# A three-block decoder layer: its prologue moved into the self-attention, and the softmax divide moved to GpSimd

## The chip, the cores and the metric

One core of a Trainium2 chip runs the kernel in one launch. The time is device microseconds (us) of that launch. Engines are called PE (TensorE; PEld is its weight load), DVE (VectorE), ACT (ScalarE), POOL (GpSimd) and SP (SyncE, which only issues DMAs here). DMAs bring data from HBM.

## The reference, cut to what matters

The input x is 128 sequences of 64 rows of 128 values. Three blocks follow each other, each with a residual and a layer norm: causal self-attention with 16 heads of width 8, cross-attention to a context, and an expert layer. Only the first block and what is prepared ahead of the blocks is touched:

```python
def sn_dense(x, W, u, sigma_param):
    v = W @ u;  v = v / norm(v)
    u2 = W.T @ v;  u2 = u2 / norm(u2)
    sigma = einsum('c,cd,d->', v, W, u2)
    return x @ (sigma_param[0] / sigma * W)
qkv = sn_dense(batch, W_qkv, u_qkv, sigma_qkv)        # split into q, k, v; 16 heads of 8
att = where(causal == 0, big_neg, einsum('bhqd,bhkd->bhqk', q, k) * hd ** -0.5)
x = einsum('bhqk,bhkd->bhqd', softmax(att), v)
x = sn_dense(x, W_proj, u_proj, sigma_proj)           # then x = layernorm(input + x)
```

The later blocks use products of weight pairs that do not depend on x: for each of 16 heads of the cross-attention a 128x128 product of Wq with Wk (`fold_a`) and of Wv with Wout (`fold_b`), and 16 such products for the keys of the expert layer (`fold_g`). They are 48 "folds", each a product over 64 rows.

## The kernel before, in words

The work is tiled in 64 pairs of sequences (128 rows of x). Each engine has its own program, and semaphores tie them together. There are three parts, and an engine starts one only when all have ended the one ahead.

**Prologue** (lines 120 to 286). SP loads the self-attention's weights and vectors, then the factors of the folds (six loads of 512 KB, line 151), the gains and the last rows. POOL makes constants, raises the four norms to a power (line 191) and clears the two expert buffers `rows` (line 193). DVE works out the spectral norms and scales `w_self` by them in three instructions (lines 225, 227 and 229). The factor that they need goes through a PE product (line 285), which stands behind the first twelve fold products (line 278). DVE and ACT copy the folds out of PSUM, and DVE builds `kv_gb` (line 243).

**Self-attention** (`self_attention`). `steps(body)` writes out a software pipeline: in step s an engine works on pairs s plus or minus a fixed distance, in the order in which the inner `step(s)` calls its stages. A pair passes: q and k products (line 432, two matmuls) and v products (line 437, two matmuls of the pair two before), called the **qkv group** here, all into bank 0 of PSUM; ACT copies q (486), spreads k into head blocks (494, four instructions) and v (512, two); PE writes the causal mask and the scores (398, 403); DVE takes the maximum (568) and subtracts it (584); ACT takes the exponential (522); PE transposes (416); ACT copies the transposes (478); PE multiplies with v (452) and with ones (458, which gives the sums of the softmax); DVE inverts the sums (606, 128x128) and multiplies (613); PE projects (390); DVE adds the residual (577) and takes moments (593, 600); POOL makes scale and shift (540 to 546); ACT writes the normed row (501).

The next qkv group waits for all readers of bank 0:

```python
wait(pe, q_copied, m.t if m.real() else PAIRS)
wait(pe, k_spread, 4 * (m.t if m.real() else PAIRS))
wait(pe, v_spread, 2 * n.t)
if m.real():
    pe.wait_ge(qt_loaded[m.slot], 16 * (m.turn + 1))
```

SP loads x three times for each pair, each into two buffers, in one queue: `xqk_t` (366), `x_t` (373, two DMAs, behind `wait(sp, v_spread, 2 * (n.t - 1))`) and `x_row` (379). The load of `xqk_t` for a later pair stands in SP's queue behind the `x_t` and `x_row` loads of the step ahead.

**Cross-attention and experts** (`cross_attention_and_experts`): not touched.

Of the kernel before, what the change touches and what calls it, by code (L numbers as in the profile page):

```python
# [57 lines left out]
def decoder_layer(nc, x, xT, ctx_in, mask, w_attn, u_attn, sig_qkv, sig_proj,  # L58
                  gains, wq_t, wk_t, wv_t, wout, ffn_wq, keys_t, w_in_last, w_out_last, table, out):
    with ExitStack() as stack:  # L60
# [50 lines left out]
        fold_done = sem("fold_done")  # L111
        fold_a_copied = sem("fold_a_copied")
        fold_copied = sem("fold_copied")
        mask_in = sem("mask_in")
        mask_ready = sem("mask_ready")


        with ExitStack() as prep:
            def prep_sb(name, shape, dt=F32):
                return prep.enter_context(nc.sbuf_tensor(name, shape, dt))  # L120

            factors = prep_sb("factors", [P, 6, 8, DIM])
            rows_i = prep_sb("rows_i", [P, KEYS], mybir.dt.int32)
            mask_u8 = prep_sb("mask_u8", [P, SEQ], U8)
            u_self = prep_sb("u_self", [P, 4 * DIM])
            wu = prep_sb("wu", [P, 4 * DIM])
            a_self = prep_sb("a_self", [P, 2])
            row_self = prep_sb("row_self", [1, 4 * DIM])
            row_sq = prep_sb("row_sq", [1, 4 * DIM])
            norms = prep_sb("norms", [1, 4])  # L130
            norms_p = prep_sb("norms_p", [1, 4])
            powers = prep_sb("powers", [1, 4])
            sigmas = prep_sb("sigmas", [1, 2])
            c_row = prep_sb("c_row", [1, 2])
            c_all = prep_sb("c_all", [P, 2])

            block = prep.enter_context(nc.Block())

            def fold_ps(n):

                return bank[:, 2 + 2 * n:4 + 2 * n, 0:2 * DIM].rearrange("p e (c d) -> p e c d", c=2)

            @block.sync
            def _(sp):
                sp.dma_start(w_self[:, :], w_attn).then_inc(self_in, 16)
                sp.dma_start(u_self[:, :], u_attn.partition_broadcast(P)).then_inc(self_in, 16)
                sp.dma_start(sigmas[:, 0:1], sig_qkv.rearrange("(a n) -> a n", a=1)).then_inc(self_in, 16)
                sp.dma_start(sigmas[:, 1:2], sig_proj.rearrange("(a n) -> a n", a=1)).then_inc(self_in, 16)
                sp.dma_start(mask_u8[:, :], mask).then_inc(mask_in, 16)
                for n, w in enumerate((wq_t, wk_t, wv_t, wout, ffn_wq, keys_t)):  # L150
                    sp.dma_start(factors[:, n, :, :], w.rearrange("(c p) d -> p c d", p=P)).then_inc(fold_in[n // 2], 16)
                sp.dma_start(gb[:, :, :].rearrange("p a b -> p (a b)"), gains.partition_broadcast(P)).then_inc(weights_in, 16)
                sp.dma_start(hid_w[:, :], w_in_last).then_inc(weights_in, 16)
                sp.dma_start(out_w[:, :, :], w_out_last.rearrange("(c p) d -> p c d", p=P)).then_inc(weights_in, 16)
                sp.dma_start(last_row[:, :], table[LAST, :].partition_broadcast(P)).then_inc(weights_in, 16)
                sp.wait_ge(weights_in, 4 * 16)

            @block.gpsimd
            def _(pool):
                made = 0  # L160

                def settle(instruction):

                    nonlocal made
                    made += 1
                    instruction.then_inc(const_step, 1)
                    pool.wait_ge(const_step, made)

                settle(nc.gpsimd.memset(ident[:, :], 0.0))
                settle(nc.gpsimd.affine_select(out=ident[:, :], in_=ident[:, :], compare_op=ALU.not_equal, fill=1.0,  # L170
                                               base=0, pattern=[[-1, P]], channel_multiplier=1))
                settle(nc.gpsimd.iota(rows_i[:, :], pattern=[[-1, KEYS]], base=KEYS, channel_multiplier=0))
                settle(nc.gpsimd.memset(powers[:, 0:2], 0.5))
                settle(nc.gpsimd.memset(powers[:, 2:4], -0.5))
                settle(nc.gpsimd.memset(eps_t[:, :], EPS))
                settle(nc.gpsimd.memset(mhalf[:, :], -0.5))
                settle(nc.gpsimd.memset(mones[:, :], -1.0))
                settle(nc.gpsimd.memset(causal[:, :, :], 0.0))
                for b in range(2):
                    half = causal[SEQ * b:SEQ * b + SEQ, :, :]  # L180
                    settle(nc.gpsimd.affine_select(out=half, in_=half, compare_op=ALU.is_ge, fill=NEG, base=0,
                                                   pattern=[[0, 4], [-1, SEQ]], channel_multiplier=1))
                settle(nc.gpsimd.memset(head_of[:, :], 1.0))
                for j in range(4):
                    quad = head_of[32 * j:32 * j + 32, :]
                    settle(nc.gpsimd.affine_select(out=quad, in_=quad, compare_op=ALU.is_ge, fill=0.0, base=0,
                                                   pattern=[[-HD, 4]], channel_multiplier=1))
                    settle(nc.gpsimd.affine_select(out=quad, in_=quad, compare_op=ALU.is_ge, fill=0.0, base=HD - 1,
                                                   pattern=[[HD, 4]], channel_multiplier=-1))
                pool.wait_ge(norm_sq, 4)  # L190
                nc.gpsimd.tensor_tensor(norms_p[:, :], norms[:, :], powers[:, :], ALU.pow).then_inc(norm_pow, 1)
                for p in range(2):
                    nc.gpsimd.memset(rows[p][:, :, :].rearrange("p h c -> p (h c)"), 0.0).then_inc(rows_zeroed, 1)

            @block.vector
            def _(dve):
                nc.vector.memset(ones_row[:, :], 1.0).then_inc(consts_ready, 1)
                nc.vector.memset(onesb_row[:, :], 1.0).then_inc(consts_ready, 1)
                dve.wait_ge(const_step, 2)
                nc.vector.tensor_copy(identb[:, :], ident[:, :]).then_inc(consts_ready, 1)  # L200
                dve.wait_ge(const_step, 3)
                nc.vector.tensor_scalar(rev_row[:, :], rows_i[:, 0:XROWS], float(XROWS - KEYS), None,
                                        ALU.add).then_inc(consts_ready, 1)

                dve.wait_ge(self_in, 4 * 16)
                nc.vector.tensor_tensor(wu[:, :], w_self[:, :], u_self[:, :], ALU.mult).then_inc(norm_a, 1)
                dve.wait_ge(norm_a, 1)
                nc.vector.tensor_reduce(a_self[:, 0:1], wu[:, 0:3 * DIM], AX_X, ALU.add).then_inc(norm_a, 1)
                nc.vector.tensor_reduce(a_self[:, 1:2], wu[:, 3 * DIM:4 * DIM], AX_X, ALU.add).then_inc(norm_a, 1)
                dve.wait_ge(norm_row, 1)  # L210
                nc.vector.tensor_copy(row_self[:, :], bank[0:1, 0, :]).then_inc(norm_copied, 1)
                nc.vector.tensor_copy(norms[:, 0:2], bank[0:1, 1, 0:2]).then_inc(norm_sq, 1)
                dve.wait_ge(norm_copied, 1)
                nc.vector.tensor_tensor(row_sq[:, :], row_self[:, :], row_self[:, :], ALU.mult).then_inc(norm_sq, 1)
                dve.wait_ge(norm_sq, 2)
                nc.vector.tensor_reduce(norms[:, 2:3], row_sq[:, 0:3 * DIM], AX_X, ALU.add).then_inc(norm_sq, 1)
                nc.vector.tensor_reduce(norms[:, 3:4], row_sq[:, 3 * DIM:4 * DIM], AX_X, ALU.add).then_inc(norm_sq, 1)
# [76 lines left out]
def self_attention(nc, bank, x, xT, X, w_self, ident, identb, causal, head_of, eps_t, mhalf, mones):  # L294

    with ExitStack() as stack:
# [175 lines left out]
        def _(act):  # L472
# [24 lines left out]
            def norm(n):  # L497
                if not n.real():
                    return
# [34 lines left out]
        def _(pool):  # L534
# [13 lines left out]
            def step(s):  # L548
                scale(s.at(-2))
# [1008 lines left out]
```

## Time and profile before

| | us |
|---|---|
| median of 3 runs | 1832.81 (1832.33 to 1834.15) |
| the profiled execution's own time | 1832.9 |
| its span, first to last instruction | 1831.2 |
| prologue, until the next part's first DMA | 31.6 |
| self-attention, until the next part's first DMA | 31.6 to 359.4 |
| cross-attention and experts | 359.4 to 1831.2 |
| busy in 31 to 345 (314 us): PE, ACT, DVE, POOL | 294.7, 262.6, 256.9, 61.6 |
| granted PE clock in 31 to 345 and in 345 to 360 | 0.99, 0.69 |

Times of single rows are from the start of the span. A PE row's end is modelled, so starts are the safer number. What an engine waited for stands in brackets with the idle time ahead of the row.

### The profile page before, as it was taken

The page shows a single profiled execution, that of the slowest core. Times are in us where ns is not written, and L with a number is a line of the kernel's source. Part 1 is how long each engine was busy: PE and PEld are TensorE (multiplying, and loading weights), DVE is VectorE, ACT ScalarE, POOL GpSimd, SP SyncE. Part 2 cuts the span into 40 slices and gives each one's busy share as a digit, 9 for nine tenths or more (in the row PEclk, how much of TensorE's full clock was granted, in tenths as well). Part 3 has the DMA queues.
Part 4 walks back from the last instruction along what each step waited for, and adds up shares of the span by engine and source line. Part 5 has one row for each costly group of instructions (what it writes and reads, how often), then busy time and mean ns, then how long its engine had stood idle before and what let it go on. Part 6 is the DMA issues. An engine that isn't in the chain of part 4 may idle for free.

```text
span 1831.2 us, 51216 instructions
## 1 busy us (share of the span) xinstructions
PE 1715.2 (94%) x14762; PEld 1321.7 (72%) x14762; DVE 1661.7 (91%) x7271; ACT 1553.3 (85%) x4806; POOL 1111.7 (61%) x1883
## 2 busy tenths in 40 slices
PE   4999999689999999999999999999999999999961
PEld 3777777477777777777777777777777777777730
DVE  4888888625999999999999999999999999999997
ACT  2888888578999999999999999999999999999942
POOL 3122222225677777777777777777777777777663
PEclk9999999889999999999999999999999999999975
DMA  4222222100011111111111111111111111111000
GB/s 116 58 54 59 55 58 57 37 10 22 23 31 29 27 28 27 38 29 36 27 30 35 34 33 33 30 31 35 29 29 32 34 33 31 29 34 29 21 24 17
DMA packets 131561, 65.19 MB, mean 36 GB/s; under 512 B 75392, under 2 KB 122880, under 8 KB 131284
## 3 DMA queue, kind: packets, MB, share of 16 engines
q1 hardware_dynamic: 90324, 34.13, 7.3%
q0 software_dynamic: 40960, 27.78, 6.0%
q8 instruction: 123, 2.02, 0.5%
q14 instruction: 154, 1.26, 0.2%
HBM read 227.03 MB, written 4.19 MB: 126 GB/s over the span
## 4 chain that ended last, share of the span: by engine, by line
PE 57%; DVE 11%; ACT 5%; issue 4%; DMA 1%; SPq 1%; POOL 1%; DVEq 0%; ACTq 0%; POOLq 0%
PE bank L830 11%; PE bank L864 9%; PE bank L882 9%; PE bank L846 9%; PE bank L873 9%; PE bank L856 5%; DVE bank L1381 2%; DVE prod L1392 2%; PE bank L908 1%; DVE bank L1425 1%; DVE key_y L1303 1%; PE bank L813 1%; PE bank L841 1%; ACT xprobs L998 1%; PE bank L891 1%
## 5 line engine op out<-in xcount | busy, mean ns | idle before, releaser
L1146 POOL DMA_INDIRECT rows<-in_table,index x512 | 527.3, 1030 | 203.8 <-issue 138.9
L998 ACT ACTIVATE xprobs<-bank,ntop 128x128 f32<-128x128 f32 x1024 | 357.9, 362 | 0.0
L846 PEld LDWEIGHTS bank<-kv_t,xq_t 128*128 128x128 f32 x2048 | 249.7, 192 | 61.5 <-issue 60.6
L830 PEld LDWEIGHTS bank<-kv_t,fold_a 128*128 128x128 f32 x2048 | 251.1, 193 | 41.8 <-ACT kv_t L977 39.8
L882 PE MATMUL bank<-fold_g,ex_t 128*128 128x512 f32 x512 | 269.4, 608 | 10.7 <-DVE row_hit L1267 5.7
L830 PE MATMUL bank<-kv_t,fold_a 128*128 128x128 f32 x2048 | 276.8, 278 | 1.8 <-ACT xq_t L988 1.3
L846 PE MATMUL bank<-kv_t,xq_t 128*128 128x128 f32 x2048 | 271.4, 276 | 0.0
L864 PE MATMUL bank<-xprobs_t,kv 128*128 128x512 f32 x512 | 264.8, 599 | 0.0
L1381 DVE SCALAR_TENSOR_TENSOR bank<-rows,lin_g,bank 128x256 f32<-128x256 f32 x512 | 244.7, 478 | 0.4
L873 PE MATMUL bank<-fold_b,z_t 128*128 128x128 f32 x2048 | 239.2, 275 | 0.7 <-ACT z_t L1024 0.7
L873 PEld LDWEIGHTS bank<-fold_b,z_t 128*128 128x128 f32 x2048 | 233.7, 192 | 1.5 <-ACT z_t L1024 1.5
L998 ACT ACTIVATION_READ_ACCUMULATOR xprobs<-bank,ntop 128x1 f32 x1024 | 208.5, 204 | 0.0
L1392 DVE CUSTOM_DVE_ANT_0 prod<-act_h,rows 128x256 f32<-128x256 f32 x512 | 190.4, 418 | 2.6 <-ACT act_h L1035 0.2
L1184 DVE TENSOR_REDUCE ntop<-bank 128x4 f32<-128x512 f32 x256 | 173.1, 676 | 17.6 <-PE bank L846 17.5
L988 ACT ACTIVATE xq_t<-bank 128x512 f32<-128x512 f32 x256 | 149.8, 585 | 40.4 <-PE bank L830 40.4
L1425 DVE SCALAR_TENSOR_TENSOR bank<-rows,lout_g,bank 128x128 f32<-128x128 f32 x512 | 175.1, 342 | 0.3
L856 PEld LDWEIGHTS bank<-ident,xprobs 128*128 128x128 f32 x1024 | 124.0, 141 | 67.2 <-issue 35.4
L540 POOL TENSOR_TENSOR var_eps<-mv,eps_t 128x1 f32<-128x1 f32 x64 | 12.2, 191 | 261.9 <-DVE mv L600 261.9
L1134 POOL TENSOR_TENSOR xprobs<-xprobs,xinv 128x512 f32<-128x512 f32 x128 | 133.3, 1041 | 54.4 <-DVE xinv L1192 47.5
L1007 ACT ACTIVATE xprobs<-xprobs,xinv 128x128 f32<-128x128 f32 x512 | 161.9, 389 | 0.0
L1024 ACT ACTIVATE z_t<-bank 128x512 f32<-128x512 f32 x256 | 150.7, 589 | 5.5 <-PE bank L864 5.5
L856 PE MATMUL bank<-ident,xprobs 128*128 128x128 f32 x1024 | 153.8, 273 | 0.4 <-ACT xprobs L1007 0.4
(163 smaller groups left out, 3808.9 us busy)
## 6 DMA issues: line engine op xcount, KB each, us to landing
x_t<-in_xT SPq DMA_DIRECT2D x128, 64.0 KB, 2.0
rows<-in_table,index POOLq DMA_INDIRECT x512, 2.8
xqk_t<-in_xT SPq DMA_DIRECT2D x64, 64.0 KB, 2.7
x_row<-in_x SPq DMA_DIRECT2D x64, 64.0 KB, 2.3
kv_in<-in_ctx SPq DMA_DIRECT2D x128, 32.0 KB, 2.0
kv_in<-X SPq DMA_DIRECT2D x128, 32.0 KB, 1.9
result<-result SPq DMA_DIRECT2D x64, 64.0 KB, 1.5
factors<-in_wq_t SPq DMA_DIRECT2D x1, 512.0 KB, 4.8
```

Of the source, the lines that this page charges most:

```text
L830: last = nc.tensor.matmul(q_ps[:, h * P:(h + 1) * P], fold_a[:, 4 * c + h, :], x_tokens, start=True, stop=True)
L846: last = nc.tensor.matmul(ps[:, i, :], q_t[n.slot][:, b, h:h + 2, :].rearrange("p h q -> p (h q)"), kv_t[n.slot][:, b, :], start=False, st ...
L856: last = nc.tensor.transpose(turned_ps[:, i * P:(i + 1) * P], probs[u % 2][:, i, :], ident[:, :])
L864: nc.tensor.matmul(z_ps, kv[n.slot][:, u % 2, :], probs_t[u % 2][:, :], start=True, stop=True).then_inc(z_done, 1)
L873: last = nc.tensor.matmul(y_ps, z_t[n.slot][:, h, :, :].rearrange("p b q -> p (b q)"), fold_b[:, h, :], start=(h == 0), stop=(h == HEADS - 1))
L882: nc.tensor.matmul(sims_ps, x_t[n.slot][:, :], fold_g[:, 4 * c:4 * c + 4, :].rearrange("p h k -> p (h k)"), start=True, stop=True).then_in ...
L998: nc.scalar.activation(probs[u % 2][:, i, :], scores_ps[u % 2][:, i * P:(i + 1) * P], ACT.Exp, bias=ntop[u % 2][:, i:i + 1], accum_out=tot ...
L1146: nc.gpsimd.indirect_dma_start(out=rows[n.slot][:, h, :], out_offset=None, in_=table, in_offset=bass.IndirectOffsetOnAxis(ap=index[n.slot] ...
L1184: nc.vector.tensor_reduce(ntop[u % 2][:, :], scores_ps[u % 2].rearrange("p (i k) -> p i k", i=4), AX_X, ALU.max, negate=True).then_inc(top ...
L1381: nc.vector.scalar_tensor_tensor(hid_ps[:, 0:FFN], weights, lin_g[:, h:h + 1], hid_ps[:, 0:FFN], ALU.mult, ALU.add).then_inc(hidden_step, 1)
L1392: nc.vector.tensor_tensor_reduce(prod[:, h, :], act_h[:, :], rows[n.slot][:, h, A_OUT:A_OUT + FFN], 1.0, 0.0, ALU.mult, ALU.add, lout[:, h ...
L1425: nc.vector.scalar_tensor_tensor(e_resid[n.slot][:, :] if h == FH else out_ps[:, 0:DIM], weights, lout_g[:, h:h + 1], out_ps[:, 0:DIM], AL ...
```

## The change

The prologue's block is gone: its work stands at the head of each engine's program inside `self_attention`. Ahead of the first step are only the loads for the spectral norms, the constants, the norms themselves and the clearing of `rows`, which POOL still starts behind its power instruction. The 48 folds become one product for each of the pairs 3 to 50, in PE's `values`, with a copy by ACT. SP issues the weight loads in its steps 0 to 9, one kind for each step, and loads `kv_gb` with eight small DMAs in place of DVE's copies. The clearing of `v_blocks` goes from DVE to POOL.

In the self-attention DVE sums the exponentials from SBUF (`sum_heads`), inverts 16 values for each row (`invert`), and POOL multiplies all 1024 (`normalise`) ahead of the transposes. The products with ones are gone, and ACT copies the head outputs (`copy_heads`). The normed row is written by POOL (`norm`). `probs` has three buffers and `resid` two. The scores run four pairs ahead of the projection (before three), and every engine's stages stand in another order.

```diff
@@ SP @@
+            def weights(t):
+                if t < 6:
+                    w = (wq_t, wk_t, wv_t, wout, ffn_wq, keys_t)[t]
+                    sp.dma_start(factors[:, t, :, :], w.rearrange("(c p) d -> p c d", p=P)).then_inc(fold_in[t // 2], 16)
...
+                if 0 <= s.t < 10:
+                    weights(s.t)
             steps(step)
+            sp.wait_ge(weights_in, 12 * 16)
@@ PE @@
+            pe.wait_ge(consts_ready, 3)
+            nc.tensor.matmul(bank[:, 1, 0:2], ones_row[:, :], c_row[:, :], start=True, stop=True).then_inc(norm_cb, 1)
+            pe.wait_ge(self_ready, 3)
+            pe.wait_ge(const_step, CONSTS)
...
             def turn(n):
-                pe.wait_ge(exp_done, n.t + 1)
+                pe.wait_ge(normalised, n.t + 1)
...
             def values(n):
-                wait(pe, heads_scaled, n.t)
+                wait(pe, heads_copied, n.t)
+                f = n.t - FOLD_FROM
+                wait(pe, fold_copied, min(f, FOLDS))
+                if 0 <= f < FOLDS:
+                    kind, lo, c = f // HEADS, XH * (f % 2), f % HEADS // 2
+                    pe.wait_ge(fold_in[kind], 2 * 16)
+                    nc.tensor.matmul(fold_ps, factors[lo:lo + XH, 2 * kind, c, :], factors[lo:lo + XH, 2 * kind + 1, c, :],
+                                     start=True, stop=True)
...
-                for e in range(2):
-                    for j in range(4):
-                        last = nc.tensor.matmul(sums_ps[32 * j:32 * j + 32, :],
...
             def step(s):
-                qkv(s.at(2))
-                values(s.at(1))
-                scores(s.at(3), s)
-                turn(s.at(2))
+                turn(s.at(1))
+                scores(s.at(4), s)
+                qkv(s.at(3))
+                values(s.at(1))
@@ ACT @@
+            def copy_heads(n):
+                act.wait_ge(pv_done, n.t + 1)
+                wait(act, projected, n.t)
+                nc.scalar.activation(heads_out_t[:, :], pv_ps, ACT.Copy).then_inc(heads_copied, 1)
+                f = n.t - FOLD_FROM
+                if 0 <= f < FOLDS:
+                    nc.scalar.activation((fold_a, fold_b, fold_g)[f // HEADS][:, f % HEADS, :], fold_ps, ACT.Copy,
+                                         scale=XH ** -0.5 if f < HEADS else 1.0).then_inc(fold_copied, 1)
...
             def step(s):
-                norm(s.at(-3))
-                v_copy(s)
-                turn_copy(s)
-                q_copy(s.at(3))
-                exps(s.at(1))
-                spread(s.at(3))
+                spread(s.at(2))
+                q_copy(s.at(2))
+                copy_heads(s.at(-2))
+                exps(s.at(1))
+                v_copy(s)
+                turn_copy(s.at(-1))
@@ POOL @@
+            pool.wait_ge(norm_sq, 4)
+            nc.gpsimd.tensor_tensor(norms_p[:, :], norms[:, :], powers[:, :], ALU.pow).then_inc(norm_pow, 1)
+            for p in range(2):
+                nc.gpsimd.memset(rows[p][:, :, :].rearrange("p h c -> p (h c)"), 0.0).then_inc(rows_zeroed, 1)
...
+            def normalise(n):
+                pool.wait_ge(inv_done, n.t + 1)
+                nc.gpsimd.tensor_tensor(probs[n.t % 3][:, :, :], probs[n.t % 3][:, :, :],
+                                        inv[:, :].rearrange("p (h k) -> p h k", k=1).broadcast_to([P, HEADS, SEQ]),
+                                        ALU.mult).then_inc(normalised, 1)
...
             def step(s):
-                scale(s.at(-2))
+                scale(s.at(-7))
+                norm(s.at(-7))
+                normalise(s.at(-3))
@@ DVE @@
+            def sum_heads(n):
+                dve.wait_ge(exp_done, n.t + 1)
+                wait(dve, inv_done, n.t)
+                nc.vector.tensor_reduce(total[:, :], probs[n.t % 3][:, :, :], AX_X, ALU.add).then_inc(summed, 1)
...
             def step(s):
-                shift(s.at(-1))
-                moments(s.at(-4))
-                aggregate(s.at(-4))
-                invert(s.at(-2))
-                tops(s)
-                residual(s.at(-3))
-                scale_heads(s.at(-2))
+                moments(s)
+                aggregate(s)
+                tops(s.at(5))
+                residual(s.at(1))
+                shift(s.at(5))
+                sum_heads(s.at(4))
+                invert(s.at(4))
```

ACT's program in one step of the full pipeline, before: between two readings of bank 0's q (line 486) it writes the probabilities, k, the normed row, v and the transposes.

```order
L486 ACTIVATE q_t<-bank 128x128
L522 ACTIVATE probs<-probs 128x1024
L494 ACTIVATE k_blocks<-bank,head_of 128x2x64 x4
L501 ACTIVATE X<-resid,mean_shift,rstd 128x128
L512 ACTIVATE v_blocks<-bank 64x8x2x8 x2
L478 ACTIVATE probs_t<-bank 128x1024
```

And in the change, in a step with a fold:

```order
L397 ACTIVATE k_blocks<-bank,head_of 128x2x64 x4
L389 ACTIVATE q_t<-bank 128x128
L419 ACTIVATE heads_out_t<-bank 128x128
L422 ACTIVATE fold_a<-bank 128x128
L429 ACTIVATE probs<-probs 128x1024
L408 ACTIVATE v_blocks<-bank 64x8x2x8 x2
L381 ACTIVATE probs_t<-bank 128x1024
```

The copy of k now comes first, two copies of 128x128 stand where the normed row's did, and the exponential stands between them and the copy of v.

SP's program in the change, in its steps 5 and 6: a weight load of 512 KB stands between the loads of x of one step and `xqk_t` of the next.

```order
L243 DMA xqk_t<-in_xT 128x128
L250 DMA x_t<-in_xT 128x2x64 x2
L256 DMA x_row<-in_x 128x128
L223 DMA factors<-in_keys_t 128x8x128
L243 DMA xqk_t<-in_xT 128x128
L250 DMA x_t<-in_xT 128x2x64 x2
L256 DMA x_row<-in_x 128x128
L225 DMA gb<-in_gains 128x768
```

Before, the same rows of x followed each other with nothing between them, and all the weight loads stood ahead of the first.

## Rows read from the trace of the kernel before

**Rows 1.** The timeline of the prologue: start us, us, engine, line, work [idle before].

```profile
10.45 1.03 POOL L191 TENSOR_TENSOR norms_p<-norms,powers 1x4 f32<-1x4 f32 x1 [3.58 <-DVE norms L217]
...
11.44 10.37 POOL L193 MEMSET rows<- 128x6144 f32 x2
...
11.70 0.15 DVE L221 TENSOR_TENSOR c_row<-c_row,sigmas 1x2 f32<-1x2 f32 x1
...
17.68 0.58 PE L285 MATMUL bank<-c_row,ones_row 1*128 1x2 f32 x2
...
18.49 3.40 DVE L225 TENSOR_SCALAR w_self<-w_self,c_all 128x128 f32<-128x128 f32 x1
...
21.95 0.27 DVE L229 TENSOR_SCALAR w_self<-w_self,c_all 128x128 f32<-128x128 f32 x1
```

**Rows 2.** The timeline: the first steps of the self-attention, and its end.

```profile
33.43 1.22 PE L432 MATMUL bank<-xqk_t,w_self 128*128 128x128 f32 x4 [4.75 <-DMA xqk_t<-in_xT]
34.69 0.28 ACT L486 ACTIVATE q_t<-bank 128x128 f32<-128x128 f32 x1 [6.58 <-PE bank L432]
34.86 1.14 ACT L494 ACTIVATE k_blocks<-bank,head_of 128x128 f32<-128x128 f32 x4
...
44.75 0.68 PE L432 MATMUL bank<-xqk_t,w_self 128*128 128x128 f32 x4 [0.47 <-ACT v_blocks L512]
...
340.46 0.68 PE L437 MATMUL bank<-w_self,x_t 128*128 128x128 f32 x4
...
358.60 0.49 ACT L501 ACTIVATE X<-resid,mean_shift,rstd 128x128 f32<-128x128 f32 x1 [2.25 <-POOL mean_shift L546]
```

**Rows 3.** The timeline of one step in the middle of the self-attention, cut.

```profile
204.55 0.89 SPq L373 DMA_DIRECT2D x_t<-in_xT  x2
...
204.92 0.68 PE L432 MATMUL bank<-xqk_t,w_self 128*128 128x128 f32 x4 [0.19 <-DMA xqk_t<-in_xT]
...
205.34 1.22 DVE L584 TENSOR_TENSOR probs<-bank,top 128x1024 f32<-128x1024 f32 x1
...
205.99 0.43 SPq L366 DMA_DIRECT2D xqk_t<-in_xT  x1
206.08 0.28 ACT L486 ACTIVATE q_t<-bank 128x128 f32<-128x128 f32 x1 [0.30 <-PE bank L437]
...
206.45 0.62 PE L458 MATMUL bank<-probs_t,ones_blocks 128*32 128x128 f32 x16
...
206.59 1.06 ACT L522 ACTIVATE probs<-probs 128x1024 f32<-128x1024 f32 x1 [0.23 <-DVE probs L584]
...
207.32 0.60 PE L398 MATMUL bank<-causal,identb 128*128 128x256 bf16 x4
...
207.56 1.13 ACT L494 ACTIVATE k_blocks<-bank,head_of 128x128 f32<-128x128 f32 x4
...
208.47 1.09 PE L416 MATMUL bank<-ident,probs 128*128 128x128 f32 x8
208.56 0.51 ACT L501 ACTIVATE X<-resid,mean_shift,rstd 128x128 f32<-128x128 f32 x1
208.65 1.22 DVE L568 TENSOR_REDUCE top<-bank 128x16 f32<-128x1024 f32 x1 [0.55 <-PE bank L403]
208.94 0.56 ACT L512 ACTIVATE v_blocks<-bank 64x128 f32<-64x128 f32 x2
...
209.76 0.46 PE L432 MATMUL bank<-xqk_t,w_self 128*128 128x128 f32 x2 [0.20 <-ACT v_blocks L512]
```

**Rows 4.** DMAs into `xqk_t` between 190 and 240 us.

```profile
DMA to landing us min/median/max: 1.8/3.3/3.6
```

**Rows 5.** POOL's widest multiplication, from the groups of instructions: busy us, mean ns.

```profile
L1134 POOL TENSOR_TENSOR xprobs<-xprobs,xinv 128x512 f32<-128x512 f32 x128 | 133.3, 1041 | 54.4 <-DVE xinv L1192 47.5
```

**Rows 6.** The timeline of the prologue: a weight load's issue, and 32 fold products.

```profile
5.64 1.57 SPq L151 DMA_DIRECT2D factors<-in_wout  x1
...
22.87 5.81 PE L278 MATMUL bank<-factors 64*128 64x128 f32 x64 [3.45 <-DVE fold_b L234]
```

More of the change, by code:

```diff
@@ new lines, in self_attention, with sb, sem @@
+def self_attention(nc, bank, x, xT, X, w_self, ident, identb, causal, head_of, eps_t, mhalf, mones,
+                   w_attn, u_attn, sig_qkv, sig_proj, mask, gains, wq_t, wk_t, wv_t, wout, ffn_wq, keys_t,
+                   w_in_last, w_out_last, table, ones_row, rev_row, key_mask, kv_gb, gb, fold_a, fold_b, fold_g, hid_w,
+                   out_w, last_row, rows):
+    with ExitStack() as stack:
+        def sb(name, shape, dt=F32):
+            return stack.enter_context(nc.sbuf_tensor(name, shape, dt))
+        def sem(name):
+            return stack.enter_context(nc.semaphore(name))
+        x_t = [sb(f"x_t{p}", [P, 2, 2, SEQ]) for p in range(2)]
+        xq_t = [sb(f"xqk_t{p}", [P, 2, SEQ]) for p in range(2)]
+        x_row = [sb(f"x_row{p}", [P, DIM]) for p in range(2)]
+        q_t = [sb(f"q_t{p}", [P, 2 * SEQ]) for p in range(2)]
+        k_blocks = [sb(f"k_blocks{p}", [P, 2, 4, SEQ]) for p in range(2)]
+        v_blocks = [sb(f"v_blocks{p}", [P, 2, 4, 4, 2 * HD]) for p in range(2)]
+        probs = [sb(f"probs{p}", [P, HEADS, SEQ]) for p in range(3)]
+        probs_t = sb("probs_t", [P, 8, P])
+        top = sb("top", [P, HEADS])
+        total = sb("total", [P, HEADS])
+        inv = sb("inv", [P, HEADS])
+        heads_out_t = sb("heads_out_t", [P, DIM])
+        resid = [sb(f"resid{p}", [P, DIM]) for p in range(2)]
+        stats = sb("stats", [P, 6])
+        mv = sb("mv", [P, 2])
+        var_eps = sb("var_eps", [P, 1])
+        rstd = sb("rstd", [P, 1])
+        nmean = sb("nmean", [P, 1])
+        mean_shift = sb("mean_shift", [P, 1])
+        GX, BX, GL, BL, GO, BO = range(6)
+        CONSTS = 20
+        FOLDS = 3 * HEADS
+        FOLD_FROM = 3
+        factors = sb("factors", [P, 6, 8, DIM])
+        rows_i = sb("rows_i", [P, KEYS], mybir.dt.int32)
+        mask_u8 = sb("mask_u8", [P, SEQ], U8)
+        u_self = sb("u_self", [P, 4 * DIM])
+        wu = sb("wu", [P, 4 * DIM])
+        a_self = sb("a_self", [P, 2])
+        row_self = sb("row_self", [1, 4 * DIM])
+        row_sq = sb("row_sq", [1, 4 * DIM])
+        norms = sb("norms", [1, 4])
+        norms_p = sb("norms_p", [1, 4])
+        powers = sb("powers", [1, 4])
+        sigmas = sb("sigmas", [1, 2])
+        c_row = sb("c_row", [1, 2])
+        c_all = sb("c_all", [P, 2])
@@ L355, in self_attention @@
         pv_ps = bank[:, 7, 0:P]
-        sums_ps = bank[:, 7, P:2 * P]
+        fold_ps = bank[:, 7, P:2 * P]
         projected_ps = bank[:, 4, 4 * SEQ:4 * SEQ + DIM]
@@ L495, in spread @@
                                          ACT.Copy, scale=head_of[:, g:g + 1]).then_inc(k_spread, 1)
-            def norm(n):
-                if not n.real():
-                    return
-                act.wait_ge(mean_shift_done, n.t + 1)
-                nc.scalar.activation(X[:, n.t, :], resid[:, :], ACT.Identity, bias=mean_shift[:, 0:1],
-                                     scale=rstd[:, 0:1]).then_inc(normed, 1)
             def v_copy(n):
@@ L553, in _ @@
         def _(dve):
[L554 to L560 removed]
+            nc.vector.memset(ones_row[:, :], 1.0).then_inc(consts_ready, 1)
```

353 lines of the change are left out of this document (135 added, 218 removed).

## The prediction

> **What bounds the kernel now.** I read first the timeline of the prologue, then the start and the end of the self-attention, then one step in its middle. The cross-attention and the experts, 1472 us of the 1831, run the same instructions on the same data before and after, so I leave them at their time. All of the result must come from the first 359 us.
>
> In the prologue [rows 1] the reader should follow one chain: POOL's power instruction ends at 11.48, DVE's factor is ready at 11.85, but PE's product that spreads it runs only at 17.68, since it stands behind twelve fold products that wait for their loads. Then a strange row: DVE's first scaling of `w_self` starts at 18.49 and takes 3.40 us, while the third, of the same size, takes 0.27. It ends at 21.89, and POOL's two clears of `rows`, which began at 11.44 and take 10.37, end at 21.81. DVE stood still until POOL had done. After that come the folds and `kv_gb`, and the first matmul of the self-attention is at 33.43 [rows 2].
>
> In the self-attention I count from qkv group to qkv group. Group 3 (counted from 0) starts at 44.75 and group 64, the last but one, at 340.46 [rows 2]: 61 periods in 295.7 us, **4.85 us each**. One step [rows 3] shows what makes it so long. PE starts the group at 204.92; ACT reads q at 206.08 (1.16), the exponentials at 206.59 (0.51, of it 0.23 waiting for DVE), k at 207.56 (0.97), the normed row at 208.56 (1.00), v at 208.94 (0.38), ends with v at 209.50 (0.56), and PE starts the next group at 209.76 (0.26), released by that copy. The sum is 4.84: a loop of PE and ACT through bank 0.
>
> A second loop is nearly as long. When v is copied (204.52), SP issues `x_t` at 204.55 and `xqk_t` at 205.99, 1.47 us behind the copy; the load lands 3.3 us later, at most 3.6 [rows 4], and serves the group after the next. Two periods are then 1.47 + 3.6 and the way from a group's start to the end of its v copy, 4.58: 9.65, or 4.83 for each pair; with the median landing 9.35, or 4.68. The group at 204.92 was indeed released by this load [rows 3].
>
> **The change part by part.**
>
> *Prologue.* The spreading product no longer waits for folds. From product to scaling took 0.81 us (17.68 to 18.49), so the first scaling could start at about 11.95 + 0.81 = 12.8. But POOL still starts its clears at 11.44 and ends at 21.81. No row shows DVE waiting across the boundary between the two clears, at 16.6. I take the case nearest to the row: DVE gets through when both are done, `w_self` is ready where it was, at 22.2, and the first qkv group starts at 22.4. The clears of `v_blocks`, by the clear's rate (6144 values in 5.2 us) 0.43 us each, lie in the 3.58 us in which POOL waited for the norms [rows 1]. x is loaded long before. Gain 33.4 - 22.4 = **11.0 us**; at most 16.0.
>
> *Start of the pipeline.* Scores 0 and 1 now stand right ahead of groups 1 and 2 (counted from 0), and group 3 needs the v copy behind exponential 1. By the rows' distances (first ACT row 1.26 behind the group, k 1.0, q 0.2, scores to maximum 1.33, maximum 1.25, subtraction 1.22) scores 0 start at 2.6 us, subtraction 0 ends at 6.4, scores 1 start at 6.6, subtraction 1 ends at 10.4, exponential and v copy at 12.0, group 3 starts at 12.3. Before it was 44.75 - 33.43 = 11.3 [rows 2]. Cost **1.0 us** (0 to 2).
>
> *The loop.* Removed from PE: the products with ones (0.55 between starts, its row 0.62 [rows 3]); added a fold for 48 pairs (32 products took 5.81 us, 0.18 each [rows 6]). PE waits for others in the loops above, so I cost both at nothing; what hides them is its wait for ACT. ACT loses the normed row (0.38 from start to start) and the 0.23 of waiting, if DVE is in time; it gains a copy of the heads and, for 48 pairs, a fold copy, each 0.17 by the distance of a q copy to the next row [rows 2]. The loop through bank 0 becomes 1.16 + 1.00 + 0.17 + 0.17 + 0.17 + 0.97 + 0.56 + 0.26 = **4.46**, without a fold 4.29. DVE is in time: the maximum starts 1.33 behind the scores (207.32 to 208.65 [rows 3]), it and the subtraction take 1.22 each and a residual of some 0.15 lies between, so the subtraction ends 3.9 behind the scores' start. The scores themselves take 1.15 (207.32 to the transposes at 208.47) and now stand right ahead of the group, so DVE is done 2.75 behind the group's start and ACT gets there at 2.67. This is tight.
>
> The loads' loop keeps its 1.47 + 3.6, and the way to the v copy shrinks from 4.58 to 4.20 (4.03 without a fold): 9.27 for two pairs, **4.64**, and 4.55. With the longest landing this loop gave 4.83 before where the trace has 4.85, so I add the same 0.02: 4.66 for the 48 pairs with folds, 4.57 for the other 13. The late group waits for loads, and ACT's gain beyond that is lost. Gain 48 x 0.19 + 13 x 0.28 = **12.8 us**. Bounds: nothing (4.85), and 4.46 and 4.29, which would be 26 us.
>
> DVE: maximum and subtraction stay (1.22 each [rows 3]); a sum over 1024 values (like the maximum, 1.22) and a short inversion (0.25 as an estimate) stand where an inversion of 128 values and a product stood. With some 0.6 for residual and moments its step is at most 4.5, below 4.66. POOL: 512 values take 1.04 us [rows 5], so 1024 take 2.08; with scale, shift and the normed row some 3.7 of 4.66.
>
> *Weight loads in the steps.* `xqk_t` stands behind a weight load in SP's queue and in the DMA queues. One issue of 512 KB held SP for 1.57 us with the queues full [rows 6], so I take 1.5 us of delay for each of the four large ones from step 3 on, 1.0 for the two small, 1.5 for the last rows, and 8 x 0.43 = 3.4 for the eight small loads of `kv_gb`. That is 11.9. A late load delays the group after the next, so loads in successive steps act on alternate groups and half of it counts: **6 us** lost (2 to 12).
>
> *The end.* Before, 358.60 + 0.49 - 340.46 = 18.6 us from group 64 to the last normed row. Now scores 63 are 1.15 ahead of that group, but the sum (1.25), inversion and POOL's 2.1 stand in the chain; I work out 18.1. Gain **0.5** (-2 to 2).
>
> Sum: -11.0 + 1.0 - 12.8 + 6.0 - 0.5 = -17.3. The profiled execution took 1832.9, the median is 1832.8: predicted **1815.6 us**.
>
> **The rivals.**
>
> *DVE gets through between the clears.* It waits from 12.8, POOL's first clear ends at 16.65. If DVE goes then, with all three scalings, `w_self` is ready at 17.3 and the result is 4.9 us less, 1810.7. Against it: the three scalings follow each other and the second clear stands ready; before, DVE came in the second clear and nothing tells who wins a boundary. The Trainium skill, "SBUF — State Buffer", "SBUF: two separate sides", says that DVE and GpSimd share a pair of ports as a lock, which whoever starts first keeps for a whole instruction. The 3.40 us row agrees; read strictly, the DVE instruction that has waited since 12.8 starts ahead of the second clear, and 1810.7 would follow. Chance 0.22.
>
> *The loads do not bind.* If `xqk_t` lands in 3.3 or less in the shorter steps, the next loop decides: transposes and projection 1.5 (transposes alone 1.29, 208.47 to 209.76 [rows 3]), scores to maximum 1.33, maximum and residual 1.4, subtraction 1.15, sum 1.25, inversion 0.35, POOL's multiplication 2.1, then the transposes two pairs later: 9.08, or 4.54 for each pair. 61 x 4.54 is 6.2 less than forecast: 1809.4. Chance 0.12.
>
> *The loop gives nothing.* ACT misses DVE's subtraction, folds and loads interfere, and the period stays 4.85: 12.8 back, 1828.4. For it: four loops between 4.45 and 4.66 leave no slack. Chance 0.16.
>
> *POOL's multiplication becomes the bound, and the kernel slower.* That loop of 9.08 us holds one multiplication of 1024 values that no row shows. Outside the loop the change gains 4.5 us, so break-even is at 4.85 + 4.5 / 61 = 4.92 a pair: a multiplication of 2.08 + 0.76 = 2.85 us. At 3.5 us the period is 5.25, 24 us more over 61, and the result 1852.8. Against it: 512 values took 1.04 throughout, in a row of the same form [rows 5]. Chance 0.10.
>
> **How the numbers follow.** Forecast 0.40, rivals 0.22, 0.12, 0.16, 0.10. The first two rivals together give 1804.5; the third 1828.4, and with more loss to weight loads it reaches 1830. Range 1804 to 1830, which leaves out the slow rival and some of the others' tails. A measurement here tells 0.2% (3.7 us) from no change: faster below 1829.1, slower above 1836.5. The forecast and first two rivals are faster, the third by half: 0.82; same 0.08; slower 0.10.
>
> **What would show it.** The first qkv group at 22.4 (or 17.6); DVE's first scaling some 9 us long; the period of groups 4.66 with folds; `xqk_t` loads as the releaser of that group more often than v; groups 4 to 10 longer than later ones; POOL's multiplication 2.1. It would be wrong if PE waited at the transposes for POOL, if the group's period in its middle were above 4.8, or if the part after 359 changed its length by more than 2 us.

## The result, and the profile after

The changed kernel takes **1811.11 us** (median of 4 runs, 1809.89 to 1811.77) against 1833.48 us (4 runs); the ratio is 0.9877, 95% interval 0.9861 to 0.9893, so 1.2% less. The profiled execution has a span of 1808.2 us against 1831.2, 23.0 less. The forecast was 1815.6 with a range of 1804 to 1830.

The prologue in the timeline of the changed kernel (the rows that answer to [rows 1] and to the first of [rows 2]):

```profile
11.64 10.36 POOL L478 MEMSET rows<- 128x6144 f32 x2
...
12.10 0.58 PE L275 MATMUL bank<-c_row,ones_row 1*128 1x2 f32 x2 [3.73 <-DVE c_row L539]
...
12.92 9.18 DVE L543 TENSOR_SCALAR w_self<-w_self,c_all 128x128 f32<-128x128 f32 x1
...
22.15 0.27 DVE L547 TENSOR_SCALAR w_self<-w_self,c_all 128x128 f32<-128x128 f32 x1
...
22.47 1.22 PE L327 MATMUL bank<-xqk_t,w_self 128*128 128x128 f32 x4 [9.79 <-DVE w_self L547]
```

The spreading product runs at 12.10 in place of 17.68, and the first scaling of `w_self` starts at 12.92. But it takes 9.18 us and ends at 22.10, 0.10 behind POOL's second clear (22.00). It did not get in between the clears, although it had been waiting since 12.92 and the first clear ended at about 16.8. The third scaling takes 0.27.

The start of the self-attention, its end, and groups 3, 12 and 64 (counted from 0) in the same timeline:

```profile
25.16 1.03 PE L293 MATMUL bank<-causal,identb 128*128 128x256 bf16 x4 [1.47 <-ACT q_t L389]
...
27.39 1.23 DVE L556 TENSOR_REDUCE top<-bank 128x16 f32<-128x1024 f32 x1 [4.97 <-PE bank L298]
...
37.57 1.22 PE L327 MATMUL bank<-xqk_t,w_self 128*128 128x128 f32 x4
...
87.25 0.68 PE L327 MATMUL bank<-xqk_t,w_self 128*128 128x128 f32 x4
...
321.63 0.68 PE L332 MATMUL bank<-w_self,x_t 128*128 128x128 f32 x4 [0.20 <-ACT v_blocks L408]
...
337.87 0.45 POOL L497 TENSOR_SCALAR X<-resid,rstd,mean_shift 128x128 f32<-128x128 f32 x1
```

One step in the middle of the changed kernel's timeline, cut to the starts that its loops go through (it answers to [rows 3]):

```profile
186.60 1.90 POOL L504 TENSOR_TENSOR probs<-probs,inv 128x1024 f32<-128x1024 f32 x1 [1.42 <-DVE inv L602]
...
186.91 0.68 PE L327 MATMUL bank<-xqk_t,w_self 128*128 128x128 f32 x4
186.99 1.23 DVE L556 TENSOR_REDUCE top<-bank 128x16 f32<-128x1024 f32 x1
...
188.08 1.14 ACT L397 ACTIVATE k_blocks<-bank,head_of 128x128 f32<-128x128 f32 x4 [0.37 <-PE bank L332]
...
188.32 1.22 DVE L572 TENSOR_TENSOR probs<-bank,top 128x1024 f32<-128x1024 f32 x1
...
188.97 1.09 PE L311 MATMUL bank<-ident,probs 128*128 128x128 f32 x8
189.09 0.29 ACT L389 ACTIVATE q_t<-bank 128x128 f32<-128x128 f32 x1
189.25 0.30 ACT L419 ACTIVATE heads_out_t<-bank 128x128 f32<-128x128 f32 x1
189.41 0.31 ACT L422 ACTIVATE fold_b<-bank 128x128 f32<-128x128 f32 x1
...
189.46 1.21 DVE L595 TENSOR_REDUCE total<-probs 128x16 f32<-128x1024 f32 x1
189.57 1.10 ACT L429 ACTIVATE probs<-probs 128x1024 f32<-128x1024 f32 x1
...
190.53 0.55 ACT L408 ACTIVATE v_blocks<-bank 64x128 f32<-64x128 f32 x2
...
191.14 0.18 DVE L588 BATCH_NORM_AGGREGATE mv<-stats 128x2 f32<-128x6 f32 x1
...
191.34 0.68 PE L327 MATMUL bank<-xqk_t,w_self 128*128 128x128 f32 x4
191.45 1.23 DVE L556 TENSOR_REDUCE top<-bank 128x16 f32<-128x1024 f32 x1
```

From group to group it is 4.43 us (186.91 to 191.34). Read ACT's column first: k at 188.08 (1.17 behind the group), q 1.01 later, the two copies of 128x128 0.16 each, the exponential 0.16 behind them, v 0.96 later, its end at 191.08, the group 0.26 behind it. Then DVE's: maximum 186.99, residual, subtraction, sum, inversion, moments, next maximum 191.45. No idle time is noted, yet DVE is not full: the maximum starts 0.31 behind the aggregate of the moments, and where DVE has no wait that distance is 0.11 (the run with the loop alone, below, in which the same seven instructions take 4.26). Here it waits for the scores. ACT's loop through bank 0 is the full one in this step. In the next step, 4.46 long, ACT's exponential starts 0.03 behind the end of DVE's subtraction (194.03 and 194.00), 0.19 behind the fold's copy in place of 0.16: there ACT waits for DVE. POOL's multiplication ends at 188.50 and the transposes start at 188.97, so it has 0.47 to spare.

The loads of `xqk_t` between 90 and 300 us landed like this in the changed kernel (before, the median was 2.9 over the same stretch, and 3.3 in the part of it that [rows 4] shows):

```profile
DMA to landing us min/median/max: 1.9/2.2/3.6
```

From group 12 to 64 the period is (321.63 - 87.25) / 52 = 4.51 us. Most periods are 4.43 to 4.46; about one group in five is released by a late load, with 0.2 to 0.8 us lost.

Where the 23.0 us come from, by these rows and those of before:

| stretch | before | after | difference | forecast |
|---|---|---|---|---|
| start to group 0 | 33.43 | 22.47 | -11.0 | -11.0 |
| group 0 to 3 | 11.32 | 15.10 | +3.8 | +1.0 |
| group 3 to 12 (with the weight loads) | 43.48 | 49.68 | +6.2 | +4.3 |
| group 12 to 64 | 252.23 | 234.38 | -17.9 | -11.1 |
| group 64 to the last normed row | 18.63 | 16.69 | -1.9 | -0.5 |
| the rest (not changed) | 1472.1 | 1469.9 | -2.2 | 0 |

The forecast's 12.8 us for 61 periods are split here by its own 0.19 and 0.28; groups 3 to 12 stand as 6.0 lost to loads less 9 x 0.19. Group 12 stood at 88.23 before.

### The profile page after: what moved, and what is told of

Its sections match the earlier page's. It is cut to its first block, busy times and chain, and to the rows that moved or that the text cites. A ratio compares the mean times of both kernels' runs of the same rounds, so it can differ in the third digit from the quotient of the medians.

```text
span 1808.2 us, 49502 instructions
## 1 busy us (share of the span) xinstructions
PE 1689.4 (93%) x13738; PEld 1306.1 (72%) x13738; DVE 1670.2 (92%) x7249; ACT 1539.1 (85%) x4850; POOL 1256.8 (70%) x2013
## 4 chain that ended last, share of the span: by engine, by line
PE 60%; DVE 10%; ACT 4%; issue 4%; DMA 1%; SPq 1%; POOL 1%; DVEq 0%; ACTq 0%; POOLq 0%
PE bank L819 11%; PE bank L871 10%; PE bank L853 10%; PE bank L835 10%; PE bank L862 9%; PE bank L845 5%; DVE bank L1370 1%; PE bank L897 1%; DVE prod L1381 1%; PE bank L830 1%; DVE bank L1414 1%; DVE key_y L1292 1%; PE bank L880 1%; PE bank L802 1%; ACT xprobs L987 1%
## 5 line engine op out<-in xcount | busy, mean ns | idle before, releaser
L504 POOL TENSOR_TENSOR probs<-probs,inv 128x1024 f32<-128x1024 f32 x64 | 121.7, 1902 | 86.7 <-DVE inv L602 86.7
```

## The experiments

Each is the changed kernel with one edit, except the loop alone, which also puts the prologue back in front, and the last, which joins several edits. The edits are cut. Groups and periods are read from its own timeline.

**The clears held back.**

```diff
+            pool.wait_ge(self_ready, 3)
             for p in range(2):
                 nc.gpsimd.memset(rows[p][:, :, :].rearrange("p h c -> p (h c)"), 0.0).then_inc(rows_zeroed, 1)
```

> The changed kernel, with POOL's two clears of rows held back until w_self is scaled. Theory 1 (DVE's scaling cannot run while POOL clears, and does not get in between the two clears): the three scalings take about 0.3 us each from 12.9 on, the first qkv group starts at about 14.0 in place of 22.5, and the kernel takes 8.4 us less, about 1802.7. Rival (the 9 us scaling waits for something else that ends at 22 us, such as the weight loads' traffic): the first group stays at 22 and the time at 1811.

Measured: 1800.18 us (4 runs), ratio to the kernel before 0.982 (0.9803 to 0.9836), 10.9 less than the changed kernel. Its timeline:

```profile
12.74 0.29 DVE L544 TENSOR_SCALAR w_self<-w_self,c_all 128x128 f32<-128x128 f32 x1
...
13.54 1.22 PE L327 MATMUL bank<-xqk_t,w_self 128*128 128x128 f32 x4 [1.03 <-DVE w_self L548]
13.55 10.38 POOL L479 MEMSET rows<- 128x6144 f32 x2 [2.04 <-DVE w_self L548]
```

The first scaling takes 0.29 in place of 9.18, and the first group starts at 13.54, 8.9 earlier. The span (1796.0) is 12.2 less than the changed kernel's: 8.9 of it here, 0.3 up to group 64, which starts at 312.45, and 3.0 behind the last normed row, in the unchanged part. That part lies between 1467 and 1472 us in all these profiles without any edit to it, so those 3.0 us are not the edit's by anything shown.

**The scaling on ACT,** with the clears where they were.

```diff
-            nc.vector.tensor_scalar(w_self[:, 0:DIM], w_self[:, 0:DIM], c_all[:, 0:1], float(HD) ** -0.5,
-                                    ALU.mult, ALU.mult).then_inc(self_ready, 1)
...
+            act.wait_ge(norm_c, 3)
+            nc.scalar.activation(w_self[:, 0:DIM], w_self[:, 0:DIM], ACT.Copy, scale=c_q[:, 0:1]).then_inc(self_ready, 1)
...
```

> The changed kernel, with the three scalings of w_self done by ACT; POOL still clears from 11.6 to 22.0. Theory 1 (a resource that only DVE and POOL share holds DVE up): ACT's scalings take 0.3 to 0.5 us each, the first qkv group starts at about 14.5, and the time is near 1803. Rival (POOL's clears hold up anything that writes w_self): ACT's scalings end only at 22 and the time stays at 1811.

Measured: 1801.87 us in one run. Its timeline:

```profile
11.23 10.36 POOL L484 MEMSET rows<- 128x6144 f32 x2
...
12.57 0.40 ACT L376 ACTIVATE w_self<-w_self,c_q 128x128 f32<-128x128 f32 x1 [7.50 <-DVE c_q L548]
...
13.72 1.22 PE L328 MATMUL bank<-xqk_t,w_self 128*128 128x128 f32 x4 [1.44 <-ACT w_self L379]
```

ACT writes the same tile in 0.40 us while POOL clears. So the clears hold up neither `w_self` nor its writers in general: it is DVE's scaling that cannot run beside them. Both runs together settle the cause of the 9 us. How the wait ends is read from the changed kernel's trace: only when both clears are through.

**All weight loads in SP's step 1.**

```diff
-                if 0 <= s.t < 10:
-                    weights(s.t)
+                if s.t == 1:
+                    for t in range(10):
+                        weights(t)
```

> The changed kernel, with all weight loads issued in SP's step 1, ahead of the wait for the first copy of q, where DVE's scaling leaves SP and the DMA queues idle until 22 us. Theory 1 (weight loads ahead of xqk_t make groups 4 to 12 late): groups 3 to 12 take 9 periods of about 4.5 in place of 49.7 us, 9 us less: about 1802. Rival (the pipeline's new order and its depth make the start slow, the loads lie beside it): groups 3 to 12 still take 47 us or more and the time is within 2 us of 1811.

Measured: 1799.14 us (4 runs), ratio 0.9814 (0.9798 to 0.9831), 12.0 less than the changed kernel. Groups 3 and 12:

```profile
36.87 1.03 PE L328 MATMUL bank<-xqk_t,w_self 128*128 128x128 f32 x4 [0.38 <-ACT v_blocks L409]
...
77.53 0.68 PE L328 MATMUL bank<-xqk_t,w_self 128*128 128x128 f32 x4
```

Nine periods in 40.7 us against 49.7: the weight loads cost 9.0, and 0.5 more ahead of group 3. The loads lay beside DVE's wait for the clears and cost nothing there. In the changed kernel the largest single loss is one late group, released by a load of `xqk_t` that stood in SP's queue behind the eight small loads of `kv_gb`. SP's queue and PE in the changed kernel:

```profile
67.68 0.89 SPq L250 DMA_DIRECT2D x_t<-in_xT  x2
...
68.61 0.47 SPq L256 DMA_DIRECT2D x_row<-in_x  x1
...
69.12 5.41 SPq L236 DMA_DIRECT2D kv_gb<-in_gains  x8
...
74.58 0.58 SPq L243 DMA_DIRECT2D xqk_t<-in_xT  x1
...
76.82 1.14 PE L327 MATMUL bank<-xqk_t,w_self 128*128 128x128 f32 x4 [4.48 <-DMA xqk_t<-in_xT]
```

Eight issues took 5.41 us (0.68 each, not the 0.43 that I had taken), and the group started 8.91 behind the one ahead. Behind the large weight loads the delay lay elsewhere: those from step 3 on held SP for 0.43 to 0.47 us each, but the loads of `xqk_t` issued right behind them (38.31, 44.46, 48.49 and 54.13) landed after 3.9, 3.6, 5.3 and 3.5 us.

**The loop alone,** with prologue, folds and weight loads in front as before.

```diff
-                f = n.t - FOLD_FROM
-                wait(pe, fold_copied, min(f, FOLDS))
-                if 0 <= f < FOLDS:
...
-                    nc.tensor.matmul(fold_ps, factors[lo:lo + XH, 2 * kind, c, :], factors[lo:lo + XH, 2 * kind + 1, c, :],
-                                     start=True, stop=True)
...
-                if 0 <= s.t < 10:
-                    weights(s.t)
```

> The new self-attention loop alone: the prologue, folds and weight loads stand in front as in the kernel before. The first qkv group is back at about 33.4 (11 us more) and groups 3 to 12 lose no time to loads (9 us less). Theory 1 (in the middle DVE's own stream of 4.45 us bounds the period, the folds cost nothing): period from group 12 on 4.45 to 4.50 as in the changed kernel, total about 1813. Theory 2 (ACT's loop through bank 0 bounds it, so that the fold's copy of 0.17 counts): period 4.28, 9 us less, total about 1804. Theory 3 (loads of xqk_t bound it): 4.50 with the same share of groups released by loads.

Measured: 1806.01 us (4 runs), ratio 0.9847 (0.9831 to 0.9864). Group 0 at 33.80, group 12 at 89.16, group 64 at 318.65: a period of 4.41. Three groups in its middle:

```profile
208.36 0.68 PE L440 MATMUL bank<-xqk_t,w_self 128*128 128x128 f32 x4
208.46 1.22 DVE L583 TENSOR_REDUCE top<-bank 128x16 f32<-128x1024 f32 x1 [0.56 <-PE bank L411]
...
210.70 0.30 ACT L519 ACTIVATE heads_out_t<-bank 128x128 f32<-128x128 f32 x1
...
211.04 1.06 ACT L525 ACTIVATE probs<-probs 128x1024 f32<-128x1024 f32 x1
...
212.72 1.23 DVE L583 TENSOR_REDUCE top<-bank 128x16 f32<-128x1024 f32 x1
...
212.81 0.68 PE L440 MATMUL bank<-xqk_t,w_self 128*128 128x128 f32 x4 [0.20 <-ACT v_blocks L508]
...
215.15 0.30 ACT L519 ACTIVATE heads_out_t<-bank 128x128 f32<-128x128 f32 x1
...
215.31 1.09 ACT L525 ACTIVATE probs<-probs 128x1024 f32<-128x1024 f32 x1
...
217.08 0.68 PE L440 MATMUL bank<-xqk_t,w_self 128*128 128x128 f32 x4
217.17 1.23 DVE L583 TENSOR_REDUCE top<-bank 128x16 f32<-128x1024 f32 x1
```

Neither theory 1 nor theory 2 holds. Undisturbed periods alternate between 4.27 and 4.45: 8.72 for two. Every second period is that of the loop through bank 0 without a fold, the other is longer. The rows show what differs. In the period of 4.45 (208.36 to 212.81) ACT's exponential starts 0.34 behind the copy of the heads, as it waits for DVE's subtraction, which ends at 211.01; DVE has no wait from 208.46 on and takes 4.26 to its next maximum. In the period of 4.27 (212.81 to 217.08) the distance is 0.16, so ACT loses nothing, and it is DVE that waits, for the scores (4.45 from maximum to maximum). A loop over two pairs of 8.7 fits (through scores, subtraction, exponential, v copy and the next group); it was not tested by itself. With folds two periods take 8.9: only the period of 4.27 grows, to 4.43. A fold costs about 0.09 us for each pair, 4 us for 48, not nothing and not the copy's whole 0.16. The loop alone gains 27.9 us over the kernel before, by the medians of that job (1833.95); putting the prologue inside with its loads as they are then loses 5.1 by the medians (1.7 between the two profiled executions, 1808.16 and 1809.89, to which the rows belong).

**The normed row back on ACT.**

```diff
@@ POOL @@
-                norm(s.at(-7))
@@ ACT @@
+                norm(s.at(-4))
                 v_copy(s)
...
```

> The changed kernel, with one part undone: ACT writes the normed row again (0.38 from start to start), between the exponential and the copy of v. Theory 1 (the loop of PE and ACT through bank 0, 4.43 in the changed kernel, is a bound): the period grows to 4.81, 52 periods from group 12 to 64 take 250 us in place of 234, and the kernel takes about 19 us more, 1830. Rival (DVE's own stream, which is as full, is the only bound, ACT has slack): period 4.5, time 1811 to 1814.

Measured: 1827.74 us (7 runs), ratio 0.9967 (0.9956 to 0.9978), 16.6 more than the changed kernel. Group 12 at 89.81, group 64 at 339.09: period 4.79. Three starts of one step in its timeline:

```profile
200.70 0.68 PE L327 MATMUL bank<-xqk_t,w_self 128*128 128x128 f32 x4 [0.38 <-ACT v_blocks L408]
...
204.29 0.54 ACT L429 ACTIVATE X<-resid,mean_shift,rstd 128x128 f32<-128x128 f32 x1
...
204.68 0.57 ACT L408 ACTIVATE v_blocks<-bank 64x128 f32<-64x128 f32 x2
...
205.51 0.68 PE L327 MATMUL bank<-xqk_t,w_self 128*128 128x128 f32 x4 [0.38 <-ACT v_blocks L408]
```

The row adds 0.39 from start to start and the period becomes 4.81 (200.70 to 205.51), with PE released by the v copy. In the pairs without a fold it is 4.65, 0.16 less: here, where ACT's loop is alone, the fold's copy counts in full. Moving this one row to POOL is most of the gain of the self-attention.

**More work on POOL.**

```diff
                 pool.wait_ge(inv_done, n.t + 1)
+                nc.gpsimd.tensor_tensor(idle[:, 0:448], idle[:, 512:960], idle[:, 512:960], ALU.mult)
...
```

> The changed kernel, with one more POOL multiplication of 448 values (about 0.9 us) ahead of the multiplication of the exponentials, on a buffer that nothing uses. Theory 1 (the rival of the prediction: a loop over two pairs through POOL's multiplication, with 0.42 us of slack in the changed kernel): period 4.46 - 0.42 / 2 + 0.45 = 4.69, 12 us more over 52 periods. Rival (POOL lies beside the work): period and time unchanged.

Measured: 1820.89 us in one run. The added multiplication took 0.93 us; group 12 at 88.85, group 64 at 332.82: period 4.69. PE now waits for POOL in its timeline:

```profile
201.06 0.93 POOL L506 TENSOR_TENSOR idle<-idle 128x448 f32<-128x448 f32 x1 [0.18 <-DVE inv L605]
...
201.95 1.91 POOL L507 TENSOR_TENSOR probs<-probs,inv 128x1024 f32<-128x1024 f32 x1
...
203.91 1.09 PE L312 MATMUL bank<-ident,probs 128*128 128x128 f32 x8 [0.20 <-POOL probs L507]
```

The rival that would have made the kernel slower is a real loop with 0.42 to 0.47 us of slack, and a POOL multiplication of 2.83 us would have cost 9.6 us over 52 periods. The real one takes 1.90. So the prediction's break-even for it, 2.85 us, was too low: at 2.83 the kernel still took 1820.9.

**Three buffers for `xqk_t`, loaded a step earlier.**

```diff
-                n = s
+                n = s.at(1)
                 if n.real():
-                    wait(sp, q_copied, n.t - 1)
-                    sp.dma_start(xq_t[n.slot][:, :, :],
+                    wait(sp, q_copied, n.t - 2)
+                    sp.dma_start(xq_t[n.t % 3][:, :, :],
...
```

> The changed kernel, with three buffers for xqk_t and its load issued one step earlier, ahead of the loads of x_t and x_row of the same step; weight loads stay where they are. Theory 1 (the groups of the middle that come late, one in five, and most of the lateness of groups 4 to 12 are loads of xqk_t that stand behind others): no group from 12 on is released by a load, the period is 4.45 in place of 4.51, and groups 3 to 12 take 9 us less: about 1799. Rival (x_t, which stays in its place, is as late): nothing changes in the middle and less than 3 us at the start.

Measured: 1797.96 us (4 runs), ratio 0.9813 (0.9798 to 0.9828), 13.2 less than the changed kernel. Group 3 at 36.64, group 12 at 78.29, group 64 at 309.21: period 4.44, and from group 12 on none is released by a load. Between groups 3 and 12 it takes 41.7 in place of 49.7; only group 11 is late, by 1.45.

**All of it together,** `kv_gb` by one load in each of the steps 6 to 13, and the qkv group ahead of the scores in PE's first steps.

```diff
+            pool.wait_ge(self_ready, 3)
...
+                if s.t == 1:
+                    for t in range(9):
+                        weights(t)
+                if 6 <= s.t < 14:
+                    gain_block(s.t - 6)
...
                 turn(s.at(1))
+                if s.t <= -3:
+                    qkv(s.at(3))
                 scores(s.at(4), s)
-                qkv(s.at(3))
+                if s.t > -3:
+                    qkv(s.at(3))
```

> The changed kernel with the clears held back, the weight loads in SP's step 1, kv_gb's eight loads one in each of the steps 6 to 13, three buffers for xqk_t with its load one step earlier, and the qkv group ahead of the scores in PE's steps up to -3. If the parts add up: 8.4 (clears), 9.5 (weight loads), 3 (loads of xqk_t in the middle), 2 (start) less than 1811: about 1788, first group at 13.5, group 12 at 66, period 4.45. If the parts collide (weight loads now run while the first groups need their x): 1793 or more, with a late group 1 or 2.

Measured: **1786.14 us** (5 runs, 1785.70 to 1788.10), ratio 0.9746 (0.9733 to 0.9760). It beats both kernels. Its groups 0, 3 (27.74), 12 and 64:

```profile
13.55 1.22 PE L330 MATMUL bank<-xqk_t,w_self 128*128 128x128 f32 x4 [1.03 <-DVE w_self L554]
...
68.05 0.68 PE L330 MATMUL bank<-xqk_t,w_self 128*128 128x128 f32 x4
...
298.66 0.68 PE L335 MATMUL bank<-w_self,x_t 128*128 128x128 f32 x4 [0.19 <-ACT v_blocks L414]
```

The period is 4.43 from group 12 on and no group of the whole loop is released by a load. The two cures for late loads overlap, so their gains do not add in full. The new order at the start gave nearly nothing: group 3 comes 14.2 behind group 0 against 15.1 and, with the loads moved alone, 14.6. Groups 1 and 2 come early (2.69 and 3.09), and group 3 then comes 8.41 behind group 2: it waits for the same chain of scores, subtraction, exponential 1 and the v copy behind it.

## Why the prediction was right, and where its sizes were off

*The prologue.* Right in size and in cause: forecast 22.4, measured 22.47. The chain read from the 3.40 us row held: the product moved to 12.1, DVE waited for both clears. The rival in which DVE gets in at 16.65 fell. With it fell the strict reading of the Trainium skill, "SBUF — State Buffer", "SBUF: two separate sides", by which the instruction that started first has the shared ports: the waiting DVE instruction started at 12.92, ahead of the second clear, and did not get them. That this scaling is shut out while a POOL clear runs, for the whole of it, agrees with the 9.18 us and with the two experiments.

*The start of the pipeline.* The term of 1.0 us was mis-sized: 3.8. Of its two reasons one held: group 3 needs the v copy behind exponential 1. The other, scores ahead of groups 1 and 2, is worth little: with the groups put first again (the last run) group 3 still came 14.2 behind group 0, 0.26 behind the end of that v copy (27.48), where the kernel before has 11.3. The place of the v copy was not changed in any run. For the size, I took the distance from scores to maximum, 1.33, from a step in the middle; at the start it is 2.23 (25.16 to 27.39), since PE's rows there are nearly twice as long (1.22 against 0.68 for the same four matmuls). Two such distances stand in the chain, and the rows of the scores ahead of group 3 are as long. Why these rows are long was not tried: the granted clock on record for 22 to 37 us is 1.00 (2.4 GHz), while the kernel before has the same 1.22 at 0.71 (30 to 37.5 us).

*The loop.* The step that failed is the load of `xqk_t`: the sum of starts through bank 0 gave 4.46 and the periods measured in most steps are 4.43 and 4.46, but I had set the loads' loop at 4.64 with the longest landing, 3.6 us, as if every load took that long. Here the median was 2.2, and only one group in five waited (11 of 52), so `xqk_t` was not the usual releaser that I had named as a sign. So 11.1 us forecast from group 12 to 64 became 17.9. The rival "the loads do not bind" was the closer one in this term, but its price was off too: its loop through POOL's multiplication, 4.54 a pair, was 0.3 too long. With 0.42 to 0.47 of slack over two pairs at 4.46 it needs about 4.24, and the run with 0.93 more on POOL bears that out (4.24 + 0.93 / 2 = 4.70, measured 4.69). Only 0.09 of the 0.3 is the 1.90 in place of 2.08.

*DVE in time.* This step failed by a little. The prediction's own figures have DVE done 2.75 and ACT there 2.67 behind the group, so ACT waits, yet no such wait stands in its sum of 4.46. In the traces the exponential of every second step waits for the subtraction, 0.03 us with folds and 0.18 without. That the sum met the measured 4.46 is in part luck: the loop through bank 0 itself is 4.43, and the 4.46 is that of the step in which ACT waits for DVE. DVE's program alone, forecast at most 4.5, is 4.26. The loops that stand close together are the one through bank 0 with a fold (two periods of 4.43) and the one over two pairs (8.89); DVE's program and POOL's loop lie some 0.2 below.

*Folds at no cost.* Not quite: some 0.09 us a pair, 4 us in all, by the loop alone against the changed kernel.

*The weight loads.* That `xqk_t` is late behind them was right, the size was short: 9.0 and 0.5 us, forecast 6. The 1.5 us of delay for each large load came from an issue that held SP for 1.57 [rows 6]; here SP was held 0.43 to 0.47, and the `xqk_t` behind landed after 3.5 to 5.3 us in place of about 2. The eight loads of `kv_gb` took 5.41 us of SP's queue in place of 3.4. That half of a delay counts did not hold for the load behind `kv_gb`: its group waited 4.48 us.

*The end.* 1.9 in place of 0.5, not looked into.

*The part that does not change* is 2.2 us shorter in this profile, more than the 2 us that I had named as a limit. Over the profiles of all kernels here it lies between 1467 and 1472, the kernel before at the upper end; whether that is chance or something handed over between the parts stays open.

The total came within 4.5 us of the forecast partly by luck, since the errors cancel in part: 2.8 and 1.9 too little loss, 6.8 and 1.4 too little gain, and the 2.2.

## What to carry to other kernels

When a loop through one engine's reads of a buffer sets the period, add up its starts from one step of the trace; taking 0.39 us of an instruction that stands inside the loop out of it is worth that for every round until the next loop is reached, and the next ones can be summed in the same way. Before loads are "spread" into a pipeline, look at what stands behind them in the issuing queue: here they cost 9.5 us inside and nothing in the 9 us in which the prologue waited anyway. And clear large buffers on POOL only when DVE has no scaling like this one that must get through.

## What was not expected of the hardware

A DVE scaling of 128x128 that waits for POOL did not get in between two clears of 5.2 us that follow each other: 9.18 us for an instruction that takes 0.29 alone. DVE's work that reads a bank of PSUM did not wait for POOL: the maximum took 1.23 us beside POOL's multiplication (186.60 to 188.50), and in the run with the scaling on ACT the subtraction, started at 19.89, took its 1.22 us while POOL cleared (11.23 to 21.59). The scaling, which waited, reads and writes SBUF, but that alone does not decide it: in the changed kernel a DVE product of two SBUF rows of 2 values took 0.15 beside the clear (11.90), the aggregate of the moments, from SBUF to SBUF, 0.18 beside POOL's multiplication (191.14), and one sum of 1024 values from SBUF 1.21 beside it (326.08, within 325.60 to 327.50), as long as without it. What sets the scaling apart was not tried.

Loads of 64 KB with the same neighbours in the same queue landed after 2.2 us in the median, where the kernel before has 2.9 between 90 and 300 us. The longer period of 4.85 is not the reason: with the normed row back on ACT the period was 4.79 and the median 2.1. What else it is was not tried.
